# Taking the identity products out of a twelve-layer transformer kernel on eight cores

## The edit

All calls of `keep_busy`, and the function itself, are taken out; every wait and every other product stays. The calls stood in the first load, in both kinds of norm, at the end of the feed-forward layers, ahead of the last turns of the expert layers, in the group norm, in the stage that prepares the decay of the gated attention, and at the end of that attention.

```diff
-def keep_busy(pe, chip, times, bank=7):
-    for _ in range(times):
-        pe.matmul(chip.psum[:, bank, 3 * P:4 * P], chip.ident[:, :], chip.ident[:, :], start=True, stop=True)
...
@@ load_stage
-        @block.tensor
-        def _(pe):
-            pe.wait_ge(ident_loaded, 16)
-            keep_busy(pe, chip, 4)
@@ norm_stage
-            else:
-                keep_busy(pe, chip, 6)
             pe.wait_ge(moments_done, 1)
-            keep_busy(pe, chip, 3)
             for t in range(TILES):
                 if t % 2 == 0:
                     pe.wait_ge(affine_ready, t // 2 + 1)
-                    keep_busy(pe, chip, (3, 3, 2, 1)[t // 2])
                 pe.wait_ge(odd_ready if t % 2 else even_ready, t // 2 + 1)
...
-            keep_busy(pe, chip, 3)
@@ normalise_stage
-            keep_busy(pe, chip, 2)
             pe.wait_ge(std_done, 1)
-            keep_busy(pe, chip, 1)
             pe.wait_ge(affine_ready, 1)
-            keep_busy(pe, chip, 2)
...
-            keep_busy(pe, chip, 2)
@@ choice and gated experts, ahead of the last turn_result
-            keep_busy(pe, chip, 2)
...
-            keep_busy(pe, chip, 2, bank=5)
@@ decay of the gated attention
             mm.then_inc(logits_done, 1)
-            keep_busy(pe, chip, 13)
             pe.wait_ge(g_done, 1)
...
-            keep_busy(pe, chip, 10)
@@ gated attention, last chunk
-                if last:
-                    keep_busy(pe, chip, 8, bank=0)
-                else:
+                if not last:
...
                     mm.then_inc(power_done, 1)
-                    keep_busy(pe, chip, 6, bank=0)
                     return
```

## The program it belongs to

```python
x = L0_attn_x
x = x + 0.5 * _L0_ffn_ref(_layernorm(x, axis=-1), L0_ffn_W1, L0_ffn_b1, L0_ffn_W2, L0_ffn_b2)
x = x + _L0_attn_ref(_layernorm(x, axis=-1), ...)       # retention, group norm
x = x + 0.5 * _L0_ffn_ref(_layernorm(x, axis=-1), ...)
x = x + 0.5 * _L1_ffn_ref(_layernorm(x, axis=-1), ...)  # 8 experts, top 2
x = x + _L1_attn_ref(_layernorm(x, axis=-1), ...)       # window of 128, softmax
x = x + 0.5 * _L1_ffn_ref(_layernorm(x, axis=-1), ...)
x = x + 0.5 * _L2_ffn_ref(_layernorm(x, axis=-1), ...)  # 8 experts, top 2
x = x + _L2_attn_ref(_layernorm(x, axis=-1), ...)       # gated linear attention
x = x + 0.5 * _L2_ffn_ref(_layernorm(x, axis=-1), ...)
x = x + 0.5 * _L3_ffn_ref(_layernorm(x, axis=-1), ...)  # each expert chooses its tokens
x = x + _L3_attn_ref(_layernorm(x, axis=-1), ...)       # random features
x = x + 0.5 * _L3_ffn_ref(_layernorm(x, axis=-1), ...)
```

## The kernel as it stood

| | |
|---|---|
| time, median of 3 runs (lowest to highest) | 1342.44 us (1341.27 to 1381.13) |
| the profiled execution: own time, span of its slowest core | 1329.29 us, 1327.5 us |
| spans of the 8 cores | 1306.4 to 1327.5 us |
| mean granted TensorE clock of a core | 0.945 to 0.974 |
| busy, slowest core: PE, DVE, ACT, POOL | 1203.5, 901.2, 692.5, 450.0 us |
| share of the span: PE, DVE, ACT, POOL | 91%, 68%, 52%, 34% |
| matmul records | 7758 |

### Profiler output for the unedited kernel

How to read it: one execution, slowest core, us unless ns; L and a number is a source line. 1 busy time by engine, 2 the same in 40 slices (tenths; PEclk the granted TensorE clock), 3 DMA queues, 4 the chain that set the end, 5 groups by cost and what they waited for, 6 DMA issues and landing times. The chain is left out here.

```text
span 1327.5 us, 21487 instructions; the slowest of 8 cores (1306.4 to 1327.5 us)
## 1 busy us (share of the span) xinstructions
PE 1203.5 (91%) x7758; PEld 983.5 (74%) x7758; DVE 901.2 (68%) x1819; ACT 692.5 (52%) x1353; POOL 450.0 (34%) x424
## 2 busy tenths in 40 slices
PE   8899999997889999999789999899799879999777
PEld 6577788864567888777677777877678668888776
DVE  2554878868978887788555554589677955455486
ACT  3203656568987665664332322375679553433364
POOL 0111344324214442354543343147456520000053
PEclk9688899997999999999799999999999989999978
DMA  2101710020016100370000000051404030000040
GB/s 64 46 2 35 227 75 0 1 96 1 2 33 199 80 1 1 95 221 14 1 0 2 1 1 1 16 166 43 136 0 128 1 102 1 1 1 1 8 120 5
DMA packets 35082, 64.16 MB, mean 48 GB/s; under 512 B 5856, under 2 KB 16928, under 8 KB 34720
## 3 DMA queue, kind: packets, MB, share of 16 engines
q1 hardware_dynamic: 34976, 62.78, 15.3%
HBM read 62.48 MB, written 0.29 MB: 47 GB/s over the span
## 5 line engine op out<-in xcount | busy, mean ns | idle before, releaser
L1613 PE MATMUL banks<-moe_a_xn_high,moe_a_w_up_high 128*128 128x512 f32 x256 | 102.6, 401 | 0.6 <-ACT moe_a_full L949 0.5
L1615 PE MATMUL banks<-moe_a_xn_high,moe_a_w_up_low 128*128 128x512 f32 x256 | 101.7, 397 | 0.0
L1614 PE MATMUL banks<-moe_a_xn_low,moe_a_w_up_high 128*128 128x512 f32 x256 | 101.7, 397 | 0.0
L115 PE MATMUL banks<-ident 128*128 128x128 f32 x506 | 80.8, 307 | 17.8 <-PEq L85 7.0
L1203 ACT ACTIVATE moe_a_silu<-banks 128x512 f32<-128x512 f32 x96 | 57.3, 598 | 68.5 <-PE banks L1615 68.2
L1203 ACT ACTIVATE moe_b_silu<-banks 128x512 f32<-128x512 f32 x96 | 57.2, 598 | 63.4 <-PE banks L1615 63.1
L115 PEld LDWEIGHTS banks<-ident 128*128 128x128 f32 x506 | 71.6, 216 | 22.3 <-issue 16.1
L1225 DVE TENSOR_TENSOR moe_a_full<-moe_a_silu,banks 128x512 f32<-128x512 f32 x96 | 65.8, 685 | 31.9 <-ACT moe_a_silu L1203 28.8
L1229 DVE TENSOR_TENSOR moe_a_hidden_low<-moe_a_full,moe_a_hidden_high 128x512 fp32r<-128x512 f32 x96 | 86.5, 902 | 0.0
L1229 DVE TENSOR_TENSOR moe_b_hidden_low<-moe_b_full,moe_b_hidden_high 128x512 fp32r<-128x512 f32 x96 | 85.8, 893 | 0.0
L1225 DVE TENSOR_TENSOR moe_b_full<-moe_b_silu,banks 128x512 f32<-128x512 f32 x96 | 65.8, 685 | 28.2 <-ACT moe_b_silu L1203 24.9
(11 more groups left out here) (568 smaller groups left out, 3349.3 us busy)
## 6 DMA issues: line engine op xcount, KB each, us to landing
moe_a_weight<-weights_by_expert SPq DMA_DIRECT2D x24, 512.0 KB, 10.2
moe_b_weight<-weights_by_expert SPq DMA_DIRECT2D x16, 512.0 KB, 9.4
moe_a_raw_up<-in_moe_up SPq DMA_DIRECT2D x2, 1024.0 KB, 12.4
moe_a_raw_down<-in_moe_down SPq DMA_DIRECT2D x2, 1024.0 KB, 13.8
window_slope<-in_win_slope SPq DMA_DIRECT2D x1, 2048.0 KB, 8.2
moe_b_raw_up<-in_moe_up SPq DMA_DIRECT2D x2, 1024.0 KB, 11.1
moe_b_raw_down<-in_moe_down SPq DMA_DIRECT2D x2, 1024.0 KB, 13.3
moe_a_raw_up<-in_moe_up SPq DMA_DIRECT2D x3, 512.0 KB, 7.1
```

The source lines that it names most:

```text
L115: pe.matmul(chip.psum[:, bank, 3 * P:4 * P], chip.ident[:, :], chip.ident[:, :], start=True, stop=True)
L1613: pe.matmul(out, w_high, x_high, start=first, stop=False)
L1614: pe.matmul(out, w_high, x_low, start=False, stop=False)
L1615: return pe.matmul(out, w_low, x_high, start=False, stop=last)
```

## Forecast, written ahead of the run

TensorE, busy 91% of the span, was taken to bound the stages where the change acts, VectorE and ScalarE the norms themselves. 1342 us plus 31 for a slower clock minus 5 of path gave 1368 us, range 1345 to 1392.

## Timing with the edit

Slower: a run takes 0.65% more time than it did.

| | before | after |
|---|---|---|
| time, median of 42 runs | 1336.10 us | 1343.42 us |
| ratio of after to before, 95% interval | | 1.0065 [1.0051, 1.0079] |
| the profiled execution: own time, span of its slowest core | 1329.29, 1327.5 us | 1341.03, 1339.2 us |
| busy PE, DVE, ACT, POOL on that core | 1203.5, 901.2, 692.5, 450.0 us | 1159.8, 895.8, 692.1, 450.1 us |
| matmul records | 7758 | 7252 |

What follows compares the result with a forecast made beforehand.

Steps and rivals of the forecast that it cites:

- TensorE's clock falls in the norms and the layers pay: Without fillers each norm becomes a gap; following products start at half clock: 2.4 us at each of 13 places, 31 us.
- The path is shorter by 0.4 us at 13 places: At the ends of 12 norms and the decay stage, removing the last fillers closes each 0.4 us sooner: 5 us back.
- Net: 1342 + 31 - 5.: Whole-kernel sum: 1342 us before, plus 31 us for the slower clock, minus 5 us of path, giving 1368 us.
- counter-case: Gaps too short for the clock to fall, or early-stage throttle near 0.8 loosens: about 1337 us; no separate chance given.

## Afterwards

### Why the prediction was wrong

**The time.** Forecast were 1368 us (1345 to 1392), from 1342 us, a rise of 1.9%; measured were 1343.4 against 1336.1 us, a rise of 0.65% or about 8.7 us. Part of the miss of the absolute figure is the base: 1342.4 us was the median of three runs, and 1336.1 us that of 42. From that base the same terms give 1362 us, still 19 us too long.

**The main cause of the outcome.** Without the identity products TensorE works little in each norm (2.04 of 7.2 us in the one ahead of the window attention), its clock falls from 2.4 to 1.2 GHz, and the layer behind starts at half clock. That costs every core about 23 us: 1310.9 to 1334.2 us over the stages of the profile, and 1311.1 to 1335.0 us as the median of undisturbed cores on another chip. It appears in the time only in part, because before the change the time was set by cores that stood at 0.81 of the clock for some 150 us (1327.5 us beside 1306 to 1315 us), and the changed kernel had no such core on the chip where both were counted by their mean clock: 58 of 80 cores before, 0 of 72 after.

**TensorE's clock falls in the norms and the layers pay (31 us forecast).** Right in mechanism and near in size. The stages that got longer did so by 27.2 us in all, 23.8 us of it in twelve stages with 1.0 to 3.5 us each, against 13 places with 2.4 us. In the norm ahead of the window attention the clock was 1.00 with 5.84 us of work and 0.68 with 2.04 us; the layer's input stage went from 14.36 to 17.17 us. With the products kept in the norms alone, on a chip where the whole cost was 22 us (1354.3 to 1376.4 us), the kernel took 1357.9 us, so 18.5 of the 22 us came back. The Trainium skill, in "TensorE: Matmul & The Clock Gate", Part 1, says that the gate is half-rate when idle and that activity releases it. The trace agrees: records of 592 ns take up to 1191 ns behind a norm. With every identity product cut from 128 to 16 columns, the clock fell as without them (210 to 238 us at half clock on cores 4 to 7, beside 197 to 221 us) though the engine counted as 85% busy in the norm ahead of the window attention; and the kernel took 1395.4 us, 19 us more than with none at all.

**The path is shorter by 0.4 us at 13 places (5 us forecast).** Right at the place read: from the last copy to the layer's first product went from 0.69 to 0.30 us. But the turns of the norm mostly run at half clock now (397 ns and not 310 a record in the mean), and the eight norms with statistics took 67.6 us and not 67.4 in sum. What came back over all stages was 3.9 us, about half of it in the first load (2.36 to 0.52 us).

**"Net: 1342 + 31 - 5."** This is the step that failed. It put the cost of an average core onto the time of the slowest core. The profile before showed core 0 at 0.81 through the early stages, and cores 0 and 1 some 15 us behind the rest; the sum took this as fixed. It was not: on the chips of the two comparisons that gave 0.65% and 0.75%, the changed kernel's profiles show no core at that level. The prediction's own counter-case named the throttle that holds the early stages near 0.8 and its loosening, but gave it an end at 1337 us, as if it came in place of the slower clock and not together with it. Worked out afterwards with both: an undisturbed core of 1311 us, plus the forecast's 31 - 5 = 26 us, is 1337 us. The slowest of eight lies 6 us above the median core (1341.2 against 1335.0 us), which gives 1343 us.

**What ties the spells to the products.** Before, cores 0 and 1 stood at 0.8125 of the clock for some 150 us while cores 2 and 3 of the same die were never at that level; with the products kept only from the fourth layer on it was cores 4 and 5, from 856 us on. The Trainium skill, in "TensorE: Matmul & The Clock Gate", Part 1, tells of a peak-current limiter that takes a die to 13/16 of the clock once a third core of the die starts dense matmuls. The level agrees (0.8125 in the clock records of the trace), the extent does not: two cores of the die had it and two had not. With the products of the late layers alone a profile shows a spell, and with those of the early layers alone the mean clocks point to one in 5 of 7 executions; the kernel with none was not run on that chip. On one chip the kernel without any identity products stood at 0.81 as well, for 354 to 371 us on four cores; there nothing was given back, and the change cost 22 us. So the spells depend on the chip as well as on the products. Why taking the products out ends them on the chip with 58 of 80 cores is not shown: that the cores cross into a dense stage at half clock, or that the mean load is lower, remain open.

### What to carry to other kernels

Work that only fills an engine's gaps is judged by what the clock does behind the gap: read the granted clock in the gap and in the next stretch, and price a fall at 1 to 3.5 us, as measured here, for each place where dense products follow. Products cut to 16 columns did not do it: the same number of them did not hold the clock and cost 19 us more than none. And when the time is that of the slowest of eight cores, first look at why that core is slowest: a cost that falls on all cores is hidden as far as the same change frees the slow ones from a throttle.

### What the hardware showed unexpectedly

- A third clock level of 0.8125 came in spells of about 160 us, on two neighbouring cores at once (20.9 to 179.3 us on core 0 and 20.7 to 179.1 us on core 1 before; 856.0 to 1016.0 us on core 4, and 0.2 us later on core 5, with the late products alone), and cost such a core 13 to 16 us. On another chip it came in stretches of 4 to 65 us, on all cores.
- Chips differ: with no identity products at all, no core of two profiled executions shows that level, and in a third, on another chip, all eight cores had it (138 to 371 us each).
- A record of 16 columns took 182 ns at the shortest, and one of 128 columns 274 ns. In the median the narrow ones took 374 ns, at a clock that had mostly fallen, and the wide ones 275 ns.
